# Distance attention: turned tokens by way of DRAM, VectorE's order at the passage from the convolution, and a second exponential over two key blocks

**Trace summary.** How to read it: one execution, slowest core, us unless ns; L and a number is a source line. 1 busy time by engine, 2 the same in 40 slices (tenths; PEclk the granted TensorE clock), 3 DMA queues, 4 the chain that set the end, 5 groups by cost and what they waited for, 6 DMA issues and landing times. The chain is left out here.

```text
span 1767.9 us, 50124 instructions; the slowest of 8 cores (1755.3 to 1767.9 us)
## 1 busy us (share of the span) xinstructions
PE 1545.0 (87%) x21404; PEld 906.3 (51%) x21404; DVE 1000.3 (57%) x2846; ACT 948.3 (54%) x1300; POOL 523.7 (30%) x400
## 2 busy tenths in 40 slices
PE   3899999999999587898889898899875889987998
PEld 1666666666666333443444343444363245545997
DVE  5576677677674444555456555555433867524544
ACT  1243443343343286787777788778732056644553
POOL 1135434534534433334445333433201001000000
PEclk9899999999999798999999999999976589988999
DMA  6442343334222022223342222211003333000001
GB/s 176 101 114 81 83 108 94 85 96 110 73 61 79 25 56 53 68 57 76 86 132 53 50 56 53 63 49 46 17 1 73 49 56 56 2 1 12 4 4 26
DMA packets 141226, 109.93 MB, mean 62 GB/s; under 512 B 98236, under 2 KB 116924, under 8 KB 139452
## 3 DMA queue, kind: packets, MB, share of 16 engines
q1 hardware_dynamic: 141000, 106.68, 24.3%
HBM read 67.72 MB, written 22.12 MB: 51 GB/s over the span
## 5 line engine op out<-in xcount | busy, mean ns | idle before, releaser
L1289 ACT ACTIVATE b_e<-b_scores,b_k 128x1024 f32<-128x1024 f32 x256 | 272.6, 1111 | 150.5 <-PE b_scores L1186 121.6
L1186 PE MATMUL b_scores<-b_y,b_xt 64*64 64x512 f32 x2048 | 270.1, 646 | 1.9 <-DVE b_y L1360 1.5
L1297 ACT ACTIVATE b_e<-b_e 128x1024 f32<-128x1024 f32 x256 | 256.0, 1054 | 0.0
L1199 PE MATMUL b_attn<-b_e,b_xn 64*64 64x512 f32 x2048 | 242.9, 589 | 0.0
L1071 POOL TENSOR_TENSOR b_sc<-b_sc,b_minus_half 128x8 f32<-128x8 f32 x64 | 105.3, 1645 | 408.0 <-DVE b_sc L1338 408.0
L1186 PEld LDWEIGHTS b_scores<-b_y,b_xt 64*64 64x64 f32 x2048 | 102.8, 201 | 97.5 <-issue 70.9
L1199 PEld LDWEIGHTS b_attn<-b_e,b_xn 64*64 64x64 f32 x2048 | 77.4, 133 | 123.1 <-issue 103.4
L2272 DVE TENSOR_REDUCE c_top<-c_rows 128x1 f32<-128x512 f32 (+3 forms) x192 | 102.1, 554 | 49.7 <-PE c_rows L1927 31.3
L2168 ACT ACTIVATE c_p<-c_keys 128x512 f32<-128x512 f32 (+3 forms) x192 | 89.8, 491 | 69.8 <-PE c_keys L1946 44.4
L1162 PE MATMUL b_work<-b_xt,b_w_z 64*64 64x256 f32 x512 | 44.4, 472 | 87.0 <-DMA b_xt<-b_tr 87.0
L1352 DVE TENSOR_TENSOR b_prod<-b_work,b_xt 128x1024 f32<-128x1024 f32 x32 | 39.2, 1224 | 119.0 <-PE b_work L1162 119.0
(11 more groups left out here) (326 smaller groups left out, 3052.1 us busy)
## 6 DMA issues: line engine op xcount, KB each, us to landing
a_land<-x_cf_dram SPq DMA_DIRECT2D x32, 512.0 KB, 7.9
x_scratch<-a_x1w SPq DMA_DIRECT2D x64, 256.0 KB, 2.0
b_xt<-b_tr SPq DMA_DIRECT2D x512, 32.0 KB, 1.9
a_xr<-x_half_dram SPq DMA_DIRECT2D x16, 512.0 KB, 9.3
a_xh<-x_scratch SPq DMA_DIRECT2D x128, 64.0 KB, 2.5
b_x2in<-x_scratch SPq DMA_DIRECT2D x32, 256.0 KB, 3.0
b_x2res<-x_scratch SPq DMA_DIRECT2D x32, 256.0 KB, 3.5
r_m_in<-stu_m_dram SPq DMA_DIRECT2D x4, 1024.0 KB, 5.3
```

The lines of the kernel that those rows point to most:

```text
L1186: t = pe.matmul(scores[cols, kb % 2, h * HT:(h + 1) * HT], by_tile(rows, m)[:, kb, cols], y[rows, m % 2, :], start=True, stop=True)
L1199: t = pe.matmul(attn[cols, a, :], xn[rows, m % 3, kb, :], e2[rows, kb % 4, h * HT:(h + 1) * HT], start=(kb == 0), stop=(kb == KB - 1))
L1289: act.activation(e1[:, kb % 4], scores[:, kb % 2], ACT.Exp, bias=k2[:, m % 2, kb:kb + 1]).then_inc(S["e1"], 1)
L1297: act.activation(e2[:, kb % 4], e1[:, kb % 4], ACT.Exp).then_inc(S["e2"], 1)
```

**Old kernel.**

| what | value |
|---|---|
| median of 3 runs | 1776.06 us (1771.5 to 1862.51) |
| the profiled execution: its own time, its span | 1769.69 us, 1767.9 us |
| cores | 1755.3 to 1767.9 us, clock 0.935 to 0.940 |
| busy: PE, DVE, ACT, POOL | 1545.0, 1000.3, 948.3, 523.7 us |
| scores (L1186), x2048 | 270.1 us busy, 64x512 |
| weighing (L1199), x2048 | 242.9 us busy, 64x512 |
| first exponential (L1289), x256 | 272.6 us busy, 1111 ns each |
| second exponential (L1297), x256 | 256.0 us busy, 1054 ns each |
| PE busy in 800-900, 900-1000, 1000-1100, 1100-1200 us | 90.08, 87.73, 90.13, 88.89 us |
| ACT busy in the same | 77.09, 74.99, 81.90, 78.97 us |
| weighing, first and last start | 619.1 and 1272.8 us |

**Reference program.**

```python
def _L2_attn_ref(inputs, rotation_params, entangle_params, Wq, Wk, Wv):
    Q = jnp.einsum('bsd,ed->bse', rotated, Wq)
    K = jnp.einsum('bsd,ed->bse', entangled, Wk)
    V = jnp.einsum('bsd,ed->bse', inputs, Wv)
    ...
    dist2 = q2[:, :, None] + k2[:, None, :] - 2.0 * qk
    scores = jnp.exp(-GAMMA * dist2)
    attn = jax.nn.softmax(scores, axis=-1)
    return jnp.einsum('bqk,bkd->bqd', attn, V)
...
x = x + _L1_conv_ref(_gn(x), ...)
t = _to_tokens(x)
t = t + _L2_attn_ref(_ln_t(t), ...)
t = t + _L2_ffn_ref(_ln_t(t), ...)
```

**Patch.** The turned tokens are stored to a scratch in DRAM by two DMAs and loaded into both copies of xt by one, in place of sixteen DMAs from tr to xt; tr is free once the stores have landed. At the last pair of the convolution VectorE takes the statistics of the first image after the fold products, and turns the first image ahead of the hidden layer's copies. ScalarE takes the second exponential of two key blocks in one instruction, 128x2048, and signals once for both.

```diff
--- before.py
+++ after.py
@@ -819,15 +819,16 @@
                 norm_scaled(q - 1)
             if not c:
                 images_done(dve)
-                later["first_statistics"]()
                 later["fold_weights"]()
             mixed(q)
             if not c:
                 later["fold_products"]()
+                later["first_statistics"]()
             turned(q)
             if not c:
                 later["second_statistics"]()
                 later["fuse_weights"]()
+                later["first_transposed"]()
             if f:
                 scores(q + 2)
             if c:
@@ -841,7 +842,6 @@
             hidden(q, 1, 0)
             hidden(q, 1, 1)
             if not c:
-                later["first_transposed"]()
                 later["first_products"]()
             if f:
                 mixture(q + 2)
@@ -899,7 +899,6 @@
     QT = T // 4
     CV = C + 1
     SLOTS = 4
-    TURNS = 16
     MOM_AT = HT - C
     def sem(name):
         return sems.new(f"b_{name}")
@@ -957,6 +956,7 @@
     x2_loaded = [sem(f"x2_loaded{k}") for k in range(SLOTS)]
     t3_stored = [sem(f"t3_stored{h}") for h in range(2)]
     res_loaded = [sem(f"res_loaded{h}") for h in range(2)]
+    tr_stored = [sem(f"tr_stored{h}") for h in range(2)]
     xt_loaded = [sem(f"xt_loaded{h}") for h in range(2)]
     ahead_loaded = sem("ahead_loaded")
     dve_chain = sem("dve_chain")
@@ -1005,15 +1005,16 @@
 
         def turn(m):
 
+            place = d["turned"][m % 2]
             sp.wait_ge(S["turned"], m + 1)
             if m >= 2:
+                sp.wait_ge(xt_loaded[m % 2], 16 * (m // 2))
+            for b in range(2):
+                sp.dma_start(place[b * SIDE:(b + 1) * SIDE].rearrange("i (a x) -> a i x", a=4), tr[:, m % 2, b]).then_inc(tr_stored[m % 2], 16)
+            if m >= 2:
                 sp.wait_ge(S["s"], (m - 1) * KB)
-            for a in range(4):
-                for b in range(2):
-                    for copy in range(2):
-                        at = copy * C + b * SIDE
-                        sp.dma_start(xt[at:at + SIDE, m % 2, a * QT:(a + 1) * QT], tr[a * SIDE:(a + 1) * SIDE, m % 2, b])\
-                            .then_inc(xt_loaded[m % 2], 16)
+            sp.wait_ge(tr_stored[m % 2], 32 * (m // 2 + 1))
+            sp.dma_start(xt[:, m % 2], place.unsqueeze(0).broadcast_to([2, C, T])).then_inc(xt_loaded[m % 2], 16)
 
         def first_loads():
             load(0)
@@ -1151,7 +1152,7 @@
 
         def norm_products(m):
 
-            pe.wait_ge(xt_loaded[m % 2], 16 * TURNS * (m // 2 + 1))
+            pe.wait_ge(xt_loaded[m % 2], 16 * (m // 2 + 1))
             if m >= 2:
                 pe.wait_ge(S["t3"], m - 1)
             elif m == 0:
@@ -1193,8 +1194,8 @@
             if g == 0 and m:
 
                 pe.wait_ge(S["ot"], m)
+            pe.wait_ge(S["e2"], m * KB // 2 + g + 1)
             for kb in (2 * g, 2 * g + 1):
-                pe.wait_ge(S["e2"], m * KB + kb + 1)
                 for rows, cols, a, h in quadrants():
                     t = pe.matmul(attn[cols, a, :], xn[rows, m % 3, kb, :], e2[rows, kb % 4, h * HT:(h + 1) * HT],
                                   start=(kb == 0), stop=(kb == KB - 1))
@@ -1285,24 +1286,24 @@
                 act.wait_ge(S["k2"], m + 1)
             act.wait_ge(S["s"], n + 1)
             if n >= 4:
-                act.wait_ge(S["e2"], n - 3)
+                act.wait_ge(S["e2"], n // 2 - 1)
             act.activation(e1[:, kb % 4], scores[:, kb % 2], ACT.Exp, bias=k2[:, m % 2, kb:kb + 1]).then_inc(S["e1"], 1)
 
-        def second_exp(m, kb):
-            n = m * KB + kb
-            act.wait_ge(S["e1"], n + 1)
+        def second_exp(m, g):
+            n = m * KB + 2 * g
+            act.wait_ge(S["e1"], n + 2)
             if n >= 4:
 
-                act.wait_ge(S["av"], n - 3)
-            act.activation(e2[:, kb % 4], e1[:, kb % 4], ACT.Exp).then_inc(S["e2"], 1)
+                act.wait_ge(S["av"], n - 2)
+            at = slice(g % 2 * 2, g % 2 * 2 + 2)
+            act.activation(e2[:, at].rearrange("p k t -> p (k t)"), e1[:, at].rearrange("p k t -> p (k t)"), ACT.Exp).then_inc(S["e2"], 1)
 
         def main():
             for m in range(ALL):
                 for g in range(KB // 2):
                     for kb in (2 * g, 2 * g + 1):
                         first_exp(m, kb)
-                    for kb in (2 * g, 2 * g + 1):
-                        second_exp(m, kb)
+                    second_exp(m, g)
                 if m == 5 * OWN:
                     act.wait_ge(S["top"], 1)
                     act.activation(k["sets"][:, 2], k["sets"][:, 1], ACT.Exp).then_inc(S["exp"], 1)
@@ -1344,7 +1345,7 @@
         def turned(m):
             dve.wait_ge(S["xn0"], m + 1)
             if m >= 2:
-                dve.wait_ge(xt_loaded[m % 2], 16 * TURNS * (m // 2))
+                dve.wait_ge(tr_stored[m % 2], 32 * (m // 2))
             dve.transpose(tr[:, m % 2].rearrange("p b (t n) -> p b n t", n=NT), xn[:, m % 3].rearrange("p n (b c) -> p b n c", b=2)).then_inc(S["turned"], 1)
 
         def products(m):
@@ -2716,7 +2717,7 @@
 def program(nc, d):
 
     d = dict(d, out=d["out"].rearrange("b y x c -> b (y x) c"))
-    scratch = {"x1": ([2, 2, P, NT * C], F32), "x2": ([ALL, P, NT * C], F32), "t3": ([OWN, T, C], F32),
+    scratch = {"x1": ([2, 2, P, NT * C], F32), "x2": ([ALL, P, NT * C], F32), "t3": ([OWN, T, C], F32), "turned": ([2, C, T], F32),
                "bounce": ([2, 2, 3, C, T], BF16), "bounce_max": ([2, 3 * 4 * NT, P], BF16)}
     for n, (s, dt) in scratch.items():
         d[n] = nc.dram_tensor(f"{n}_scratch", s, dt, kind="Internal").ap()
```

**After the run.** Run time went up by 11.8%.

The kernel took 1984.39 us (median of 4 runs, 1980.72 to 2057.08) where the kernel before took 1774.16 us: 1.1184 times as long, with an interval of 1.115 to 1.1217. The profiled execution took 1983.01 us, with a span of 1981.2 us. Medians here are over all runs of a kernel, among them some that a lower clock on one die disturbed; ratios leave those out.

A forecast was written before the change was run, and what follows sets the result against it. TensorE's wait for the turned tokens was taken to bound the attention's rounds, then its own work; 60 us from the rounds and 7 at the start gave 1773 - 67 = 1706 us. Predicted 1708 us, 1688 to 1738 with 8 chances in 10.

The forecast's parts named there:

- the load's term: In the passage from turn to xt: the 512 KB load takes 5 us, judged from r_m_in and a_xr.
- The way to a slower kernel: Load as slow as a_xr, stores 3.5 us: passage 14.2 us, kernel 1826 us; slower by over 2% given 0.03.
- The store's term: In the passage: two store issues of about 0.7 us together, then a landing like x_scratch's, 2.0 us.
- What a longer passage costs: In the attention's rounds: a passage 1.8 us longer adds that in every round, 31 x 1.8 us.
- The wait for xt: TensorE's idle before the norm products, 2.24 us a round, would fall to 0.3: gain 31 x (2.24 - 0.3) = 60 us.
- TensorE's own work: In the attention: with the wait covered, TensorE's work bounds a round, at about 17.8 us.
- the start: First round: an earlier first turn and the shorter passage win 7 of the 9.6 us wait.
- The wide exponential: ScalarE saves some 0.1 us a pair, but the weighing waits for both blocks; counted as zero.

**Why the prediction was wrong.**

The prediction was 1708 us, a gain; the kernel took 1984 us, and 1774 before the change.

**Main cause.** The single load of xt names its two copies as the slowest dimension of its source, and was carried by about two of the sixteen DMA engines: their mean busy share was 0.11 and 0.13 while it ran almost alone. The norm products started 12.3 to 15.2 us after its issue. With the same load cut by copy, each part 64 rows, the parts landed in 4.0 us, with a share of 0.44, and the kernel took 1729.45 us. Cut by columns, so that each part kept the 2, it took 1992.29 us; cut by copy but with a gap in the scratch that made 2 the slowest dimension again, 2018.2 us. With the sixteen DMAs of before put back and the rest of the change kept, it took 1774.67 us, so the loss lies in the passage alone.

By the Trainium skill, DMA: Bandwidth & Descriptors, section "Why a DMA increments its semaphore by 16 and not by 1", the number of engines is the largest up to 16 that divides the slowest dimension, other than 1, of both access patterns; its "Rules for kernel authors" warn of "a leading zero-stride broadcast of c copies". The traces agree, with an eighth of the engines busy on average, and the run with the gap, which has no broadcast, was as slow.

**The step that failed** is the load's term in the sum of the passage (the way of the tokens from the turn to xt), "I take 5 us", from 1024 KB of another load, r_m_in, that landed in 5.3 us. The passage was summed to 8.4 us and measured 18.4 on average, of which 12.3 to 15.2 us lay between the load's issue and the norm products. The term went by bytes; but the dimensions were in the diff, and r_m_in's pattern starts with 128 partitions. Taken from a row of the same size but another shape, the term was 2.5 to 3 times too small. The way to a slower kernel that the prediction named, a load as slow as that of a_xr at 9.3 us and stores of 3.5 us, named the right terms, but with both too small (a passage of 14.2 us, 1826 us in all) and the load's for another reason: it put the slowness down to fuller queues, and here the load was slow while the DMA engines stood at 0.11 and 0.13.

**The store's term** missed too. It took 2.0 us to landing, from a store of 128 rows. The two stores name four column groups first, and the load could go 4.8 us after the first issue, where 2.7 had been summed; with one store of 128 rows it could go after 2.1 us. Beside the load this was the smaller miss, but not a small one: with the stores left as they were the kernel took 1729 us, and with one store of 128 rows and four loads of 32 rows it took 1666.79 us. How much of those 60 us is the store's is open, as the load's form changed too and TensorE was granted 0.81 for a part of the slower run.

**What a longer passage costs** was priced as so much in every round, and that was nearly right. The round is a loop: norm products, product, projection, turn (which VectorE takes behind the projection), passage, norm products. In one round after, 8.5 us lie from the norm products to the turn, 1.1 us is the turn and 18.1 us the passage to the next: 1021.72 to 1049.47, 27.8 us. On average over 31 rounds the passage grew from 12.5 to 18.4 us and the round from 20.7 to 27.5: 5.9 us of the 6.8, or 183 of some 211 us.

What the prediction left out is that the wait has a second cost. TensorE idled 7.5 us a round on average (240.4 us in all, against 87.0 before), its granted clock stood at 0.50, the lower level (1.2 GHz), as it began again, and the next matmuls ran at about half speed (3.64 us in place of 1.95 for sixteen of the scores). That is the 60.1 us by which its busy time grew with the same instructions. But the loop did not grow by as much: from the norm products to the turn it takes 8.0 us in place of 7.1, at most 28 us in all. How much of that is the clock's isn't shown, since in the kernel before the turn waited for GpSimd and here it doesn't.

**What was right.** The wait for xt was what could be won, and a short passage wins it: with one store of 128 rows and four loads of 32 rows, a passage of 7.7 us where 8.4 had been summed, the profiled execution took 1666.79 us. That is 103 us under the profiled execution of before (1769.69), where the prediction's sum had 67. The surplus is in the rounds, 558.6 us from the first weighing to the last against 653.7: 3.1 us a round, where 1.94 had been counted. The wait for xt fell from 87.0 us to 8.2, and TensorE's busy time by another 32.3 us with the same instructions (the scores' matmuls took 251.0 us in place of 270.1). Its granted clock was 0.98 to 1.00 in the hundreds of us from 700 to 1100, where it had been 0.93 to 0.98; the sum had counted nothing for that. That the clock stays up wherever TensorE doesn't wait can't be said: in the kernel that loads by copy it was 0.81 over 100 us without any wait. Most rounds took 17.0 us, 17.6 on average, near the 17.8 that the prediction gave for TensorE's own work. The first weighing began 8.9 us earlier, near the 7 us counted for the start. The wide exponential was counted as zero: ScalarE's busy time in it is 11 us less (256.0 to 244.8), and with it and VectorE's order alone the kernel took 1774.67 us, no difference. Whether it brings anything once the passage is short was not run.

**What to carry to other kernels.**

Before a DMA's time is taken from another's row, compare the slowest dimension of both its sides, not only the bytes: here two loads of 256 KB landed in 4.0 us each where that dimension was 64, and the same 512 KB could be used only 12.3 to 15.2 us after the issue where it was 2. Write one DMA for each copy rather than one with the copies in front, and look at the DMA share while the transfer is alone: a share of 1/8 with a consumer waiting was the sign here. In a loop that waits for a transfer, look at the clock that the wait costs as well, but price it by how much the loop grows: here TensorE's busy time grew by 60.1 us and the loop, apart from the passage, by at most 28.

**What the runs showed of the hardware.**

- The same 64 rows of 4 KB, named as one dimension of 64 or as two blocks of 32 that lie 256 bytes apart, differ by some 290 us in this kernel (1729.45 and 2018.2 us), though the bytes and the row lengths are the same.
- A transfer on few engines holds up those behind it that use all: x2in, 256 KB over 128 rows, landed in 9.5 us (14.0 at most) where it had taken 3.0, and in 3.2 once the load was cut by copy.
- Leaving SBUF and coming back by DRAM was faster than sixteen DMAs within SBUF: 7.7 us against 12.4 from the turn's end to the norm products, as sixteen issues take SyncE 11.07 us and five take about 3.5.
- One activation over 2048 columns took 1912 ns; two over 1024 took 1054 ns each by the profile, and 2.00 us back to back. The wide form saved 0.09 us a pair.
